# A decoder's routing stage: shared-expert parts in another order, first expert's data made ready earlier

## The edit

Four things change.

1. The statistics of batch 0 and their power are issued in cross attention, at step 32, by DVE ahead of its last three settlements and by POOL behind one of its additions.
2. `shared_order` has up(0, 0) in turn 0, up(0, 1) in turn 1, down(0) and up(1, 0) in turn 2, up(1, 1) in turn 3, and down(1) at the end. On DVE a turn's down parts stand right behind `choose`, its up parts behind `scaled`, and `place` last. The four `pick` steps for `G.GI` stand between the parts at the end.
3. The transposition of the slot table and the copy to `W.TI` stand behind up(3, 1), ahead of down(3).
4. ACT makes the high half of expert 0's weights behind the loop, POOL the low half behind its scatters; then POOL issues the fetches of experts 0 and 1. All this lies in the routing stage and no longer in the experts' stage. `W.Xe` serves as the buffer of h in routing and of the fetched rows after.

```diff
@@ cross_dve
     for n in range(O.N + 4):
         j = n - 3
+        if n == O.N:
+            e.wait_ge(S["b_X"], 8)
+            ln_stats_dve(e, S, dv, G, range(4))
@@ cross_pool
+        if n == O.N:
+            ln_rstd_pool(e, S, G, range(4), 5)
@@
+def expert_rows(e, W, G, hscr, x):
+    z = x % 2
+    for s in range(4):
+        e.indirect_dma_start(out=W.Xe[:, z, s, :], out_offset=None, in_=hscr,
+                             in_offset=bass.IndirectOffsetOnAxis(ap=W.TI[:, 4 * x + s:4 * x + s + 1], axis=0)).then_inc(G.xrows[z], 16)
@@ shared_order
-    return ([], [up(0, 0), up(0, 1)], down(0) + [up(1, 0)], [up(1, 1)] + down(1),
-            [up(2, 0), up(2, 1)] + down(2) + [up(3, 0), up(3, 1)] + down(3))[n]
+    return ([up(0, 0)], [up(0, 1)], down(0) + [up(1, 0)], [up(1, 1)],
+            down(1) + [up(2, 0), up(2, 1)] + down(2) + [up(3, 0), up(3, 1)] + down(3))[n]
@@ route_pe
     for part in shared_order(B):
         shared(part)
-    e.wait_ge(S["c_tf"], 16)
-    e.transpose(ps[:, 0, 0:128], M.tf[:, :], G.ident).then_inc(S["c_tfp"], 1)
+        if part == ("up", B - 1, 1):
+            e.wait_ge(S["c_tf"], 16)
+            e.transpose(ps[:, 0, 0:128], M.tf[:, :], G.ident).then_inc(S["c_tfp"], 1)
@@ route_act
+    for k in range(0, 6, 2):
+        e.wait_ge(G.wload[0], 32)
+        e.activation(W.wh[:, k:k + 2, :], W.wr[:, 0, k:k + 2, :], ACT.Copy).then_inc(S["c_wh"], 1)
@@ route_dve
-    stats(0)
...
         choose(b)
+        for part in shared_order(b):
+            if part[0] == "down":
+                shared(part)
         if b + 1 < B:
             norms(b + 1)
             scaled(b + 1)
-        parts = shared_order(b)
-        for part in parts[0:2]:
-            shared(part)
+        for part in shared_order(b):
+            if part[0] == "up":
+                shared(part)
         place(b)
-        for part in parts[2:]:
-            shared(part)
     e.wait_ge(dv.sem, place.slot)
-    for b in range(B):
-        pick(b, 1, M.pg[:, b, :, :], G.GI)
     for part in shared_order(B):
         shared(part)
-    e.wait_ge(S["c_tfp"], 1)
-    e.tensor_copy(W.TI[:, :], ps[:, 0, 0:128])
+        if part in (("down", 1, 3), ("up", 2, 0), ("up", 2, 1), ("up", 3, 0)):
+            b = (("down", 1, 3), ("up", 2, 0), ("up", 2, 1), ("up", 3, 0)).index(part)
+            pick(b, 1, M.pg[:, b, :, :], G.GI)
+        if part == ("up", B - 1, 1):
+            e.wait_ge(S["c_tfp"], 1)
+            e.tensor_copy(W.TI[:, :], ps[:, 0, 0:128]).then_inc(S["c_TI"], 1)
@@ route_pool
-    rstd(0)
...
+    for j, k in enumerate(range(0, 6, 2)):
+        e.wait_ge(S["c_wh"], j + 1)
+        e.tensor_tensor(W.wl[:, k:k + 2, :], W.wr[:, 0, k:k + 2, :], W.wh[:, k:k + 2, :].bitcast(F32), ALU.subtract)
+    for z in range(2):
+        e.wait_ge(S[f"c_hd{z}"], 32)
+    e.wait_ge(S["c_TI"], 1)
+    for x in range(2):
+        expert_rows(e, W, G, hscr, x)
@@ expert_sp
         if x + 2 < 32:
-            e.wait_ge(S["x_wl"], 3 * x + 3)
+            if x:
+                e.wait_ge(S["x_wl"], 3 * x)
             expert_load(e, a, W, G, x + 2)
@@ expert_act
-    split_w(0)
     turn(0)
@@ expert_pool
-    fetch(0)
-    split_w(0)
-    fetch(1)
```

More of the change, by code:

```diff
@@ L1022, in expert_weights_memory @@
     W.wr = sb("x_wr", [128, 2, 6, 512])
+    W.wh, W.wl = sb("x_wh0", [128, 6, 512], FR), sb("x_wl0", [128, 6, 512], FR)
+    W.Xe = sb("x_Xe", [128, 2, 4, 512])
     return W
@@ L1029, in expert_load, with route_memory @@
     e.dma_start(W.wr[:, z, 4:6, :], a["L0_ffn_w2"][x].rearrange("(k p) n -> p k n", p=128)).then_inc(G.wload[z], 16)
-def route_memory(sb):
+def expert_rows(e, W, G, hscr, x):
[3 more added lines that the diff above has]
+                             in_offset=bass.IndirectOffsetOnAxis(ap=W.TI[:, 4 * x + s:4 * x + s + 1], axis=0)).then_inc(G.xrows[z], 16)
+def route_memory(sb, W):
     M = Mem()
+    M.h = W.Xe
     M.SI = sb("c_SI", [128, NT, 4], U32)
-    M.y, M.h, M.hT = sb("c_y", [128, 4, 512]), sb("c_h", [128, 2, 4, 512]), sb("c_hT", [128, B, 4, 512])
+    M.y, M.hT = sb("c_y", [128, 4, 512]), sb("c_hT", [128, B, 4, 512])
     M.nw, M.gw = sb("c_nw", [128, 512]), sb("c_gw", [128, 4, 32])
@@ L1175, in norms @@
         mean, var, r = G.mv[:, ts, 0], G.mv[:, ts, 1], G.rs[:, ts]
-        e.wait_ge(S["ln_rstd"], b + 1)
+        if b:
+            e.wait_ge(S["ln_rstd"], b)
         t = dv.inc(e.tensor_tensor(M.ss[:, ts], var, r, ALU.mult))
@@ L1337, in route_pool, with expert_memory @@
         scatter(b, 3)
-def expert_memory(sb):
+    for j, k in enumerate(range(0, 6, 2)):
[6 more added lines that the diff above has]
+        expert_rows(e, W, G, hscr, x)
+def expert_memory(sb, W):
     M = Mem()
-    M.Xe = sb("x_Xe", [128, 2, 4, 512])
-    M.wh, M.wl = sb("x_wh", [128, 2, 6, 512], FR), sb("x_wl", [128, 2, 6, 512], FR)
+    M.Xe = W.Xe
+    M.wh, M.wl = (W.wh, sb("x_wh1", [128, 6, 512], FR)), (W.wl, sb("x_wl1", [128, 6, 512], FR))
     M.XH, M.XL = sb("x_XH", [128, 4, 512], FR), sb("x_XL", [128, 4, 512], FR)
@@ L1380, in turn @@
         z = x % 2
-        e.wait_ge(S[f"x_g{z}"], 64 * (x // 2 + 1))
+        e.wait_ge(G.xrows[z], 64 * (x // 2 + 1))
         for s in range(4):
@@ L1392, in expert_pe @@
         e.wait_ge(S["x_XL"], 4 * x + 4)
-        e.wait_ge(S["x_wl"], 3 * x + 2)
+        if x:
+            e.wait_ge(S["x_wl"], 3 * x - 1)
         for g, c0 in enumerate((0, 256, 128, 384)):
@@ L1396, in expert_pe @@
                 e.wait_ge(S["x_eA" if g % 2 == 0 else "x_eV"], 2 * (x - 1) + g // 2 + 1)
-            mm3(e, ps[:, 4 + g, :], [(M.wh[:, z, k, c0:c0 + 128], M.wl[:, z, k, c0:c0 + 128], M.XH[:, k, :], M.XL[:, k, :]) for k in range(4)]).then_inc(S["x_up"], 1)
+            mm3(e, ps[:, 4 + g, :], [(M.wh[z][:, k, c0:c0 + 128], M.wl[z][:, k, c0:c0 + 128], M.XH[:, k, :], M.XL[:, k, :]) for k in range(4)]).then_inc(S["x_up"], 1)
         if x + 1 < 32:
@@ L1400, in expert_pe @@
         e.wait_ge(S["x_gl"], 2 * x + 2)
-        e.wait_ge(S["x_wl"], 3 * x + 3)
+        if x:
+            e.wait_ge(S["x_wl"], 3 * x)
         for s in range(4):
             cs = slice(s * 128, s * 128 + 128)
-            mm3(e, ps[:, 4 + s, :], [(M.gh[:, k, cs], M.gl[:, k, cs], M.wh[:, z, 4 + k, :], M.wl[:, z, 4 + k, :]) for k in range(2)]).then_inc(S["x_dn"], 1)
+            mm3(e, ps[:, 4 + s, :], [(M.gh[:, k, cs], M.gl[:, k, cs], M.wh[z][:, 4 + k, :], M.wl[z][:, 4 + k, :]) for k in range(2)]).then_inc(S["x_dn"], 1)
 def expert_act(e, S, M, W, G):
@@ L1415, in split_w @@
                 e.wait_ge(S["x_dn"], 4 * (x - 1))
-            e.activation(M.wh[:, z, k:k + 2, :], W.wr[:, z, k:k + 2, :], ACT.Copy).then_inc(S["x_wh"], 1)
+            e.activation(M.wh[z][:, k:k + 2, :], W.wr[:, z, k:k + 2, :], ACT.Copy).then_inc(S["x_wh"], 1)
     def turn(x):
@@ L1478, in fetch @@
     def fetch(x):
-        z = x % 2
-        if x >= 2:
-            e.wait_ge(S["x_tr"], 4 * (x - 1))
-        for s in range(4):
-            e.indirect_dma_start(out=M.Xe[:, z, s, :], out_offset=None, in_=hscr,
-                                 in_offset=bass.IndirectOffsetOnAxis(ap=W.TI[:, 4 * x + s:4 * x + s + 1], axis=0)).then_inc(S[f"x_g{z}"], 16)
+        e.wait_ge(S["x_tr"], 4 * (x - 1))
+        expert_rows(e, W, G, hscr, x)
     def split_w(x):
@@ L1488, in split_w @@
         for j, k in enumerate(range(0, 6, 2)):
[L1489 removed]
+            e.wait_ge(S["x_wh"], 3 * (x - 1) + j + 1)
             if x >= 2:
                 e.wait_ge(S["x_dn"], 4 * (x - 1))
[L1492 to L1496 removed]
+            e.tensor_tensor(M.wl[z][:, k:k + 2, :], W.wr[:, z, k:k + 2, :], M.wh[z][:, k:k + 2, :].bitcast(F32), ALU.subtract).then_inc(S["x_wl"], 1)
     for x in range(32):
@@ L2579, in build @@
             with ExitStack() as ctx:
-                M = route_memory(lambda name, shape, dt=F32: sb(name, shape, dt, ctx))
+                M = route_memory(lambda name, shape, dt=F32: sb(name, shape, dt, ctx), W)
                 route_sp(nc.sync, SM, a, M, W, G, hscr, slotscr)
```

11 lines of the change are left out of this document (5 added, 6 removed).

## The program it belongs to

```python
h = rmsnorm(layernorm(x)) * norm_w                  # 2048 tokens x 512
scores = softmax(h @ gate_w.T)                      # 32 experts
topk_w, topk_ids = top_k(scores, 4); topk_w /= topk_w.sum(-1)
# each (token, expert) pair gets a slot: its rank among the pairs of that expert
buf[expert, slot] = h[token]                        # 32 x 512 slots
eo = (silu(buf @ w13_gate) * (buf @ w13_up)) @ w2   # per expert, 512 -> 256 -> 512
routed[token] += eo[expert, slot] * topk_w
shared = (silu(h @ shared_gate_w) * (h @ shared_up_w)) @ shared_down_w
x = x + layernorm(x) + routed + shared
```

## Where the time went without the edit

| | |
|---|---|
| median of 3 runs | 3586.13 us (3585.26 to 3598.68) |
| the profiled execution | 3596.01 us, of which the profile's span is 3594.7 us |
| mean granted TensorE clock | 0.937 of 2.4 GHz |
| PE busy | 3165.8 us, 88% of the span |
| DVE busy | 1933.7 us, 54% |
| ACT busy | 1539.4 us, 43% |
| POOL busy | 1327.9 us, 37% |

### Its profile

One profiled execution on the slowest core, in us unless ns is written; L12 is line 12 of the kernel. 1 busy time (PEld: TensorE's weight loads), 2 busy tenths in 40 slices (PEclk: granted clock), 3 DMA queues, 4 the chain that ended last, 5 costly groups with the idle time before them and its releaser, 6 DMA issues.

```text
span 3594.7 us, 47120 instructions
## 1 busy us (share of the span) xinstructions
PE 3165.8 (88%) x17559; PEld 2157.2 (60%) x17591; DVE 1933.7 (54%) x3310; ACT 1539.4 (43%) x2701; POOL 1327.9 (37%) x1270
## 2 busy tenths in 40 slices
...
DMA packets 134085, 206.37 MB, mean 57 GB/s; under 512 B 10810, under 2 KB 64911, under 8 KB 132708
## 3 DMA queue, kind: packets, MB, share of 16 engines
...
...
## 4 chain that ended last, share of the span: by engine, by line
PE 54%; DVE 17%; ACT 7%; issue 6%; POOL 2%; DMA 2%; POOLq 0%; ACTq 0%; SPq 0%; DVEq 0%; another core or an unknown queue 0%
PE ps L1370 9%; PE ps L1372 9%; PE ps L1371 9%; PE ps L829 3%; PE ps L840 3%; PE ps L797 2%; PE ps L2179 2%; DVE d_PTl L1894 2%; DVE d_mx L1879 2%; PE ps L1090 2%; PE ps L2210 2%; ACT d_PTh L1793 1%; DVE d_qk L1871 1%; PE ps L2200 1%; ACT d_qk L1778 1%
## 5 line engine op out<-in xcount | busy, mean ns | idle before, releaser
L1987 POOL TENSOR_SCALAR d_P<-d_P,d_rv 128x128 f32<-128x128 f32 (+3 forms) x256 | 277.1, 1095 | 553.3 <-DVE d_rv L1887 553.2
L937 DVE TENSOR_REDUCE b_mx<-ps 128x2 f32<-128x1024 f32 x256 | 312.3, 1223 | 117.0 <-PE ps L818 115.2
L904 ACT ACTIVATE b_PT<-ps 128x512 f32<-128x512 f32 x512 | 278.5, 599 | 62.3 <-PE ps L829 58.2
L1492 POOL TENSOR_TENSOR x_wl<-x_wr,x_wh 128x1024 fp32r<-128x1024 f32 x96 | 227.4, 2394 | 184.6 <-ACT x_wh L1416 184.6
L1786 ACT ACTIVATE d_P<-ps,d_nb 128x128 f32<-128x128 f32 (+3 forms) x256 | 135.3, 529 | 258.9 <-DVE d_nb L1881 254.9
L829 PE MATMUL ps<-b_Q,b_KT 64*128 64x512 f32 x512 | 208.7, 470 | 19.3 <-ACT b_PT L904 19.2
L1370 PE MATMUL ps<-d_xh,d_wh 128*128 128x512 f32 x512 | 216.1, 422 | 1.6 <-DVE d_xl L1856 1.6
L818 PE MATMUL ps<-b_KT,b_Q 64*128 64x512 f32 x512 | 205.5, 483 | 4.0 <-DVE b_mx L937 3.1
L1371 PE MATMUL ps<-d_xl,d_wh 128*128 128x512 f32 x512 | 204.5, 399 | 0.0
L1372 PE MATMUL ps<-d_xh,d_wl 128*128 128x512 f32 x512 | 203.8, 398 | 0.0
L1894 DVE TENSOR_TENSOR d_PTl<-ps,d_PTh 128x384 fp32r<-128x384 f32 (+1 forms) x192 | 114.7, 598 | 165.2 <-ACT d_PTh L1793 165.2
...
## 6 DMA issues: line engine op xcount, KB each, us to landing
...
x_wr<-in_L_ffn_w SPq DMA_DIRECT2D x32, 512.0 KB, 8.5
d_w<-in_L_attn_W_Q SPq DMA_DIRECT2D x32, 256.0 KB, 3.1
d_w<-in_L_attn_W_K SPq DMA_DIRECT2D x32, 256.0 KB, 4.2
d_w<-in_L_attn_W_V SPq DMA_DIRECT2D x32, 256.0 KB, 4.9
d_wo<-in_L_attn_W_O SPq DMA_DIRECT2D x16, 512.0 KB, 3.5
...
```

The source lines that it names most:

```text
L904: e.activation(M.PT[:, half, v % 2, 2 * p + y, :], ps[:, 4 + y, :], ACT.Exp, scale=0.25).then_inc(S["b_ex"], 1)
L937: e.tensor_reduce(M.mx[:, r % 2, q, :], ps[:, 2 * (t % 2):2 * (t % 2) + 2, :], AX.X, ALU.max).then_inc(S["b_mx"], 1)
L1492: e.tensor_tensor(M.wl[:, z, k:k + 2, :], W.wr[:, z, k:k + 2, :], M.wh[:, z, k:k + 2, :].bitcast(F32), ALU.subtract).then_inc(S["x_wl"], 1)
L1987: e.tensor_scalar(P, P, M.rv[:, y, q:q + 1], None, ALU.mult).then_inc(S["d_nm"], 1)
```

## Forecast, written ahead of the run

No engine bounds the routing stretch; a chain through DVE and TensorE does, with POOL's queue second. -3.3 - 18.0 - 2.1 - 5.7 = -29.1 us, from the median 3586.1 to 3557; range 3549 to 3572.

## Timing with the edit

The edit saved 0.51% of the run time.

| | before | the change | ratio |
|---|---|---|---|
| median, run beside each other (6 runs each) | 3587.29 us | 3569.86 us (3566.44 to 3575.28) | 0.9949 (0.9930 to 0.9968) |
| the profiled execution, its span | 3596.01, 3594.7 us | 3575.28, 3574.0 us | |
| mean granted TensorE clock | 0.937 | 0.941 | |

Faster by 17.4 us, 0.5%, where 29.1 were forecast: inside the range, 13 us above the predicted time. Of TensorE's busy time nothing is gone (3161.8 us against 3165.8); what went is standing time.

The account below looks back on a forecast made before the run.

Parts of the forecast that it names:

- rival B: Routing stage: POOL decides, its scatter calls lengthen beside DVE work; +12 to +13 us, time 3569; chance 0.11.
- rival A: Loop: TensorE's clock stays down longer, through up(0,0) and batch 1's logits; +6 us, time 3563; chance 0.15.
- Part 1: Batch 0's statistics, moved into cross attention, leave the path to the first h; -3.3 us (ends -4.1 and -2.5).
- Parts 2 and 3: Loop, logits 0 to up(2,0): 94.6 to 76.6 us, -18.0; tail to the last addition: -2.1 (ends 0 and -3).
- Rival C: Loop: moving TensorE's parts doesn't shorten the chain through DVE, only the other terms count; -11 us, time 3575; chance 0.07.
- D: TensorE's clock falls to half at each wait and the shared parts run there; slower, 3629 us; chance 0.03.
- POOL's queue: Second chain in routing: scatters, powers, inverses, split; never dry from 1159.4, through at 1255.8, one microsecond before `x_TI`.
- Part 4: Hand-over from the last addition to the first expert matmul: 13.7 to 8.0 us, -5.7 (ends -8.4 and -3).
- The collision: Tail: POOL's split meets DVE's pick(3) on the shared port; 0 or 0.8 us against ag(3,1).
- The clock: Transposes and logits leave TensorE at half clock; the skill's rule would end logits some 3 us earlier, 3554; no chance given.

Follow-up runs that it names:

- the order alone: The kernel before with only the new order of the shared expert's parts and the picks between up parts; 0.9943 of before, first expert matmul at 152.7 us.
- the change again: The unaltered change, run a second time against before; median 3564.9 us, 0.9947 of before.
- one fetch: The change with only expert 0's fetches in the routing stage, expert 1's moved to the next; median 3558.2 us, 0.9934 of before.
- the early report: The change, but POOL reports to the barrier before its eight fetches and has no drain there; median 3555.8 us, 0.9917 of before.

## Looking back

### Why the prediction was right, and where it failed

The time lies in the range, and that is in part luck. 3569.9 is by number rival B's 3569, whose mechanism didn't come, and the range reached so far up only for B. The forecast's own sum with the upper ends of parts 1, 3 and 4 is 3562.6, and with rival A's 6 us on top 3568.6.

- **Part 1, -3.3:** right, 3.3 alone (168.8 against 172.1), first transpose at 4.15.
- **Parts 2 and 3, -18.0 and -2.1:** right, 18.2 and 1.6 with the order alone. up(0,0) took 9.8 us, as forecast (1143.44 to the ranks at 1153.22), TensorE's longest wait in the loop is 4.11 us (it was to be none over 4), and up(2,0) started within 0.4 us of the forecast. Rival C, that moving TensorE's parts doesn't shorten DVE's chain, falls with this, and so does D: of batches 2 and 3 no shared part but down(3) ran cold in the change. Against their usual 3.60 and 7.13 us the shared parts lost some 9 us to half clock in the change and some 11 in before, an estimate from the rows of their first halves and of down.
- **POOL's queue:** right. Its split ended at 1255.7 for the forecast 1255.8; B did not come. (One row is misread: of the 16.3 us of waits for `c_SI` in before 6.95 stand ahead of the first call, and 9.3 behind it. The sum doesn't use them.)
- **Part 4, -5.7: failed,** about +2.0 measured, and with it all but 0.8 us of the error of 8.5 (29.1 - 20.6). The step is "From there 0.4 us to the next stage", from POOL's last fetch call to TensorE's first transpose: it was 6.8 (1268.61 to 1275.39), of which 6.5 are the drain at the barrier, which stands behind the calls. Another 2.0 us are the last call itself, which ended 139.7 us from the stage's start for the forecast 137.7, most of them by the collision. The row for the drain was there in before, ending 5.3 us behind the last scatter call; TensorE's tail hid it, and I read only rows of engines, not of the drain. The change moved the last indirect call from the open start of one stage to the closed end of another, and so put that wait on the path for the first time.
- **The collision, "0 or 0.8 us, inside the ends":** it cost 3.3 us at the last addition, 1.5 of wait and 1.7 of half clock in down(3) (8.83 against 7.13), of which the drain hid all but 1.4. I had the mechanism and its partner; two sizes were off. The product was held through all three subtractions (7.03 us), and behind a wait of 2.31 us TensorE ran at half clock, which windows show at 0.59 from 1258 on. The same stood in the change again and with one fetch (2.31 and 2.32 us of wait, 8.83 both); with the early report a wait of 2.11 us left it at 1.00 and down(3) at 7.13. The Trainium skill, "SBUF — State Buffer" (Who interferes with whom), lets one instruction hold the pair for its whole length; the rows here show a longer hold, over three instructions in a row, and they decide.
- **The clock, "I go by the rows":** a conclusion from one execution. In before and in eight more profiles transposes and logits left the clock at half; in three, ahead of which the program is the same as in seven of these, it rose in them. The Trainium skill, "TensorE: Matmul & The Clock Gate" (What's actually happening), has the gate follow how busy TensorE has been, whatever it does. In those three the trace agrees with it; in the nine it does not. The 3 us that the rule promised exist, in some executions (140.8 against 137.6 for one source), and a chance of its own was due to it.

Between the marks -29.1 was forecast and -20.6 came; the medians differ by 17.4, since the profiled execution of before lay 9 us above its median and that of the change 5.
